# A graph network's aggregation: the guard on the counts as a sum by ScalarE's copy, and a signal of their own for the targets' one-hots

## The diff under test

ScalarE's copy of the counts now also writes its sum over the free dimension into `cnt_tops`, and VectorE's maximum and its semaphore are gone. The guard thus compares sums with 256 where it compared maxima. VectorE's first one-hots of a task, those of the targets, raise a semaphore of their own, `targets_built`. TensorE waits for it ahead of the row sums; its wait for all one-hots of the task moves from the task's start to the counts.

```diff
+        ctx.enter_context(nc.allow_low_precision(reason="sums of counts are whole numbers, refused from 256 on"))
...
+        targets_built = sem("targets_built")
...
-        counts_maxed = sem("counts_maxed")
...
                 act.wait_ge(task_used, c + 1)
                 if not first:
                     act.wait_ge(counts_stored[s], 16 * half_c)
-                    act.wait_ge(counts_maxed, c - 1)
-                act.activation(cnt[:, s, :], ps[:, 4, 0:CNT], ACT.Copy).then_inc(counts_copied, 1)
+                act.activation(cnt[:, s, :], ps[:, 4, 0:CNT], ACT.Copy, accum_out=cnt_tops[:, ds(c, 1)])\
+                   .then_inc(counts_copied, 1)
...
                 if gathers:
                     dve.tensor_tensor(oh_dst[:, s, :, :], iota_ps[:, 0:WINDOW].unsqueeze(1).to_broadcast([P, TILES, WINDOW]),
-                                      adj[:, at].unsqueeze(2).to_broadcast([P, TILES, WINDOW]), ALU.is_equal)
+                                      adj[:, at].unsqueeze(2).to_broadcast([P, TILES, WINDOW]), ALU.is_equal)\
+                       .then_inc(targets_built, 1)
...
-            def largest(c, s):
-                dve.wait_ge(counts_copied, c + 1)
-                dve.tensor_reduce(cnt_tops[:, ds(c, 1)], cnt[:, s, :], AX.X, ALU.max).then_inc(counts_maxed, 1)
...
-                if not isinstance(c, int) or c > 0:
-                    largest(c - 1, (n + 1) % 2)
...
-                dve.wait_ge(counts_maxed, SUPERS)
+                dve.wait_ge(counts_copied, SUPERS)
...
                 if not isinstance(o, int) or o > 0:
                     pe.wait_ge(sums_copied, o)
+                pe.wait_ge(targets_built, o + 1)
                 for k in range(0, TILES, 2):
...
                     pe.wait_ge(agg_added, added)
+                pe.wait_ge(onehots_built, c + 1)
                 for k in range(TILES):
                     last = pe.matmul(ps[:, 4, 0:CNT], oh_lo[:, s, k, :], oh_key[:, s, k, :], start=(k == 0), stop=(k == TILES - 1))
...
-                pe.wait_ge(onehots_built, c + 1)
                 for m, x in early[:1]:
                     windows_of(d, m, x)
...
                     o = GATHERED + i
-                    pe.wait_ge(onehots_built, SUPERS - 3 + i + 1)
                     sums_of(o, i % 2, o // 2, i % 2)
```

More of the change, by code:

```diff
@@ L1604, in _ @@
                 add(o - 1, supertile_of(SPARSE - 1, UNITS - 1))
-                largest(LAST - 3, 1)
                 build(LAST, 0, LAST)
@@ L1608, in _ @@
                 take_rows(ROUNDS, TAIL)
-                largest(LAST - 2, 0)
                 out_of(UNITS - 2)
@@ L1613, in _ @@
                 add(o + 1, LAST - 1)
-                largest(LAST - 1, 1)
                 add(o + 2, LAST)
-                largest(LAST, 0)
                 for b in range(BATCHES):
```

## The program it belongs to

```python
edge_index = jnp.stack([src, dst])
h = jnp.maximum(_layernorm(x, axis=-1), 0.0)
# layer 1 (dense network on nodes, messages summed by target)
h0 = relu(h @ pre_w1 + pre_b1) @ pre_w2 + pre_b2
msg = relu(h0[src] @ conv_w + conv_b)
agg = segment_sum(msg, dst, num_segments=12500)
out = relu(concatenate([h0, agg], -1) @ post_w1 + post_b1) @ post_w2 + post_b2
x = x + tanh(out)
# layer 2
h = jnp.maximum(_layernorm(x, axis=-1), 0.0)
tmp = take(take(h, dst), dst)
return x + segment_sum(tmp, src, num_segments=12500)
```

## Where the time went without the edit

| | before |
|---|---|
| time, median of 3 runs | 3500.75 us (3495.33 to 3505.66) |
| profiled execution, time | 3496.03 us |
| profiled execution, span | 3494.0 us |
| TensorE matmul (PE) busy | 2849.0 us, 82% |
| TensorE weight load (PEld) busy | 2176.6 us, 62% |
| VectorE (DVE) busy | 2800.0 us, 80% |
| ScalarE (ACT) busy | 1502.7 us, 43% |
| GpSimd (POOL) busy | 2441.7 us, 70% |
| mean granted TensorE clock | 0.899 |
| HBM traffic | 231 GB/s over the span |

### Its profile

How to read it: one execution, slowest core, us unless ns; L and a number is a source line. 1 busy time by engine, 2 the same in 40 slices (tenths; PEclk the granted TensorE clock), 3 DMA queues, 4 the chain that set the end, 5 groups by cost and what they waited for, 6 DMA issues and landing times.

```text
span 3494.0 us, 80957 instructions
## 1 busy us (share of the span) xinstructions
PE 2849.0 (82%) x28955; PEld 2176.6 (62%) x28968; DVE 2800.0 (80%) x3728; ACT 1502.7 (43%) x2114; POOL 2441.7 (70%) x2566
## 2 busy tenths in 40 slices
PE   7946677789889888888888888798898887987775
PEld 5834455567666676667666576676676665765554
DVE  6978766679878888888988888898888888667764
ACT  3522334345455455455445454454454554441111
POOL 3247777777777776777777777777777776777773
PEclk9967888889999999999999999999999999998657
DMA  7346777788788788888888888888888887887675
GB/s 186 145 126 165 222 230 233 214 249 265 231 253 270 226 272 250 234 261 272 238 251 250 237 258 261 242 266 240 247 264 238 253 262 225 264 269 188 178 183 135
DMA packets 425274, 808.34 MB, mean 231 GB/s; under 512 B 250354, under 2 KB 251634, under 8 KB 424224
## 3 DMA queue, kind: packets, MB, share of 16 engines
q0 software_dynamic: 162432, 497.45, 48.8%
q1 hardware_dynamic: 248677, 304.78, 29.3%
q10 hardware_dynamic: 13776, 0.81, 0.3%
HBM read 750.42 MB, written 54.99 MB: 231 GB/s over the span
## 4 chain that ended last, share of the span: by engine, by line
PE 28%; DVE 21%; POOL 15%; DMA 15%; issue 14%; ACT 4%; DVEq 3%; SPq 0%; POOLq 0%; ACTq 0%
POOL gat_f L818 15%; PE ps L1802 11%; DMA gat_f<-msg_table,idx 9%; DVE onehots L1375 8%; PE ps L1776 4%; DMA over<-msg_table 4%; PE ps L1753 4%; DVE onehots L1373 2%; ACT over L936 2%; DVEq L1384 2%; PE ps L1788 2%; DVE over L1408 2%; PE ps L1765 2%; DVE over L1406 1%; PE ps L1869 1%
## 5 line engine op out<-in xcount | busy, mean ns | idle before, releaser
L818 POOL DMA_INDIRECT gat_f<-msg_table,idx x2520 | 2389.7, 948 | 945.1 <-issue 702.8
L1375 DVE TENSOR_TENSOR onehots<-ps,key 128x2352 bf16<-128x2352 f32 x403 | 1045.8, 2595 | 0.0
L1802 PE MATMUL ps<-over 128*128 128x272 bf16 x6468 | 867.4, 294 | 126.1 <-ACT over L936 78.3
L1802 PEld LDWEIGHTS ps<-over 128*128 128x128 bf16 x6468 | 656.5, 103 | 303.4 <-ACT over L936 79.4
L1753 PE MATMUL ps<-gat_f,onehots 128*64 128x256 bf16 x7560 | 571.3, 297 | 303.4 <-DMA gat_f<-msg_table,idx 238.4
L936 ACT ACTIVATE over<-over 128x1088 bf16<-128x1088 uint8 (+1 forms) x308 | 696.2, 2260 | 11.7 <-issue 10.1
L1753 PEld LDWEIGHTS ps<-gat_f,onehots 128*64 128x64 bf16 x7560 | 415.1, 118 | 435.2 <-issue 324.4
L926 ACT ACTIVATE over<-ps 128x392 uint8<-128x392 f32 x748 | 370.6, 495 | 733.7 <-PE ps L1788 729.8
L1776 PE MATMUL ps<-onehots 128*128 128x294 bf16 x3224 | 547.8, 319 | 36.8 <-DVE over L1386 34.3
L1386 DVE TENSOR_TENSOR over<-ps,over 128x128 f32 x315 | 90.6, 288 | 564.0 <-PE ps L1765 501.7
L1373 DVE TENSOR_TENSOR onehots<-ps,slo 128x1024 bf16<-128x1024 f32 x403 | 488.9, 1213 | 4.9 <-DVE over L1420 3.6
(11 more groups left out here) (225 smaller groups left out, 1882.8 us busy)
## 6 DMA issues: line engine op xcount, KB each, us to landing
over<-msg_table SPq DMA_DIRECT2D x154, 768.0 KB
over<-msg_table SPq DMA_DIRECT2D x154, 576.0 KB
gat_f<-msg_table,idx POOLq DMA_INDIRECT x2520
count_table<-cnt SPq DMA_DIRECT2D x403, 73.5 KB
c_batch<-count_table SPq DMA_DIRECT2D x154, 178.5 KB
msg_table<-onehots SPq DMA_DIRECT2D x24, 768.0 KB, 3.2
packed_list<-packed_list SPq DMA_DIRECT2D x7, 362.5 KB, 6.4
over<-count_table SPq DMA_DIRECT2D x2, 955.5 KB
```

The lines of the kernel that those rows point to most:

```text
L818: pool.indirect_dma_start(gat[:, i % 2 * TILES + k, :], None, msg_table, bass.IndirectOffsetOnAxis(ap=idx[:, i, k:k + 1], axis=0))\
L1375: dve.tensor_tensor(oh_key[:, s, :, :], iota_ps.unsqueeze(1).to_broadcast([P, TILES, CNT]), key[:, at].unsqueeze(2).to_broadcast([P, TILES ...
L1802: last = pe.matmul(ps[:, 1 + half, 0:2 * SLOTS], rows_in[:, q % 2, j, at:at + P], staged[:, q % 2, j, :], start=(q == 0 and j == 0 and par ...
```

## Expected

GpSimd's own gather time, 3153 of 3236 us, was taken to bound the kernel, leaving 83 us. 3500.75 - 27 (about a third of the 83) + 5 (the sum's price) = 3479 us, range 3445 to 3503 us.

## Timing with the edit

Run time stayed within half a per cent, down by 0.31%.

| | before | after |
|---|---|---|
| median of 12 executions each | 3499.29 us | 3490.39 us |
| ratio, 95% interval | | 0.9969, 0.9954 to 0.9984 |
| profiled execution: span | 3494.0 us | 3490.4 us |
| VectorE busy | 2800.0 us | 2654.1 us |
| ScalarE busy | 1502.7 us | 1539.9 us |

A forecast was written before the change was run, and what follows sets the result against it.

The forecast's parts named there:

- The pace: GpSimd's gathers: 2520 x 1.251 = 3153 of 3236 us are its own, so faster VectorE or TensorE returns at most 83 us.
- The step that failed: TensorE's row sums start before the widest one-hots are done; of 42.8 us waits some move to the counts; buffers free earlier.
- the relief of VectorE: 403 maxima of 0.450 us leave VectorE, 181 us; much only lengthens its 501.7 us wait for TensorE's turned sums.
- The term that was too large: GpSimd's waits for TensorE to free gather buffers: about a third of the 83 us returns, 27 us.
- The price of the sum: ScalarE's copy also gives its sum: up to half of 0.415 us over 76 turns, at most 16 us; 5 us taken.
- The rival in the prediction: The sum delays the counts' bank release in most of 403 tasks by 0.2 us, 80 us: 3530 us; chance of slower 0.13.

The follow-up runs named there:

- the signal alone: Kernel before plus targets_built and the moved TensorE waits, the maximum staying on VectorE: 3493.00 us against 3493.27 us, ratio 0.9998.
- the guard's move alone: Changed kernel with TensorE's wait for all one-hots back at the task's start, no targets_built: ratio to before 0.9948 (3471.97 us), again 0.9946 (3481.28 us).
- the guard's move alone, without the sum: The guard's move alone with the sum left out of ScalarE's copy, so nothing is guarded: 3483.56 us against 3497.14 us of before, ratio 0.9957.
- after, without the sum: Changed kernel with the sum left out of ScalarE's copy, so nothing is guarded: 3469.21 us, ratio to before 0.9940.
- dense product with two parts of three: Changed kernel with the rows' third part loaded but not multiplied in TensorE's dense product: 3451.20 us against 3500.57 us of before, ratio 0.9872.
- dense rows loaded with two parts of three: Changed kernel loading two of three parts of the dense rows, TensorE multiplying an old third: 3442.25 us against 3500.57 us of before, ratio 0.9827.
- seven gathers of eight: Changed kernel without one gather of each task from the third gathered task on, TensorE summing old rows: 3281.96 us against 3500.57 us of before, ratio 0.9382.

## Looking back

### Why the prediction was right in direction and range, and too large in size

**The pace, rightly named: the gathers.** The prediction said that GpSimd issues gathers almost without a pause (2520 x 1.251 = 3153 us of 3236 us), so that only the rest of 83 us can come back to a faster VectorE or TensorE. With 313 of the 2520 gathers left out, and all other engines' work kept, the changed kernel took 3281.96 us against 3500.57 us of before, 219 us less, ratio 0.9382. That is not only the 62 MB that these gathers would have moved: with 70 MB of other rows not loaded and all gathers kept the ratio was 0.9827. TensorE's granted clock rose with it, from 0.900 to 0.923, as it waited 102.1 us for gathered rows instead of 241.8, so part of the 219 us may be TensorE's own. The traces show it in another way too, from the first gather's start to the last's, and what of the span lies outside of it:

| profiled kernel | gathers, first to last start | rest of the span | GpSimd's waits for TensorE |
|---|---|---|---|
| before | 3235.4 us | 258.6 us | 113.1 us |
| the signal alone | 3235.5 us | 260.2 us | 103.3 us |
| after | 3230.9 us | 259.5 us | 105.3 us |
| after, profiled once more | 3211.2 us | 260.7 us | 74.9 us |
| the guard's move alone | 3207.9 us | 257.1 us | 77.0 us |
| the guard's move alone, profiled once more | 3230.8 us | 260.0 us | 96.0 us |
| the guard's move alone, without the sum | 3204.8 us | 261.2 us | 83.7 us |
| after, without the sum | 3201.6 us | 257.1 us | 70.8 us |
| dense product with two parts of three | 3186.2 us | 257.8 us | 57.7 us |
| dense rows loaded with two parts of three | 3180.9 us | 260.6 us | 44.5 us |
| seven gathers of eight | 3012.6 us | 259.6 us | 282.9 us |

The rest of the span is 257 to 261 us in every kernel: all that any of them gained was gained in the stretch of the gathers. With eight gathers to a task none got below 3180 us there, near GpSimd's own 3153 us, not even with 165 us off TensorE's busy time. The Trainium skill, in Perfetto Trace Analysis, section DMA Instruction — SWDGE (GPSIMD), says that such an instruction's interval in the profile ends when the descriptors are built and not when the data has moved. The trace agrees: with one gather of eight left out, a landing that it dates comes 3.1 us after the gather's issue, where the interval has a median of 0.947 us.

**The main cause of the outcome: VectorE was relieved, and VectorE did not set the pace.** Its busy time fell by 146 us (2800.0 to 2654.1), and its wait for the sums that TensorE turns grew by 121 us (501.7 to 623.1). What came back shows in the stretch of the gathers, where GpSimd's waits for TensorE to free a buffer are shorter than before in every kernel of the table with all gathers (44.5 to 105.3 us, were 113.1). With only the maximum replaced by ScalarE's sum the kernel measured 0.9948 (0.9927 to 0.9969) and 0.9946 (0.9923 to 0.9969), with only the new signal 0.9998 (0.9974 to 1.0023): the gain is the guard's, that is the 403 maxima that VectorE no longer takes. The prediction put these at 403 x 0.450 = 181 us. They were worth 146 us, 0.36 us each, because in the trace of before the next VectorE instruction mostly starts 0.37 us after the maximum does, before its 0.450 us have passed.

**The step that failed: that the new signal helps.** The prediction counted both the relief of VectorE and the new signal toward TensorE freeing buffers earlier. With the signal TensorE's row sums no longer wait until VectorE has built the widest one-hots, those of the keys, and this wait of 42.8 us did go. The time did not: the signal alone measured 0.9998 (0.9974 to 1.0023), and side by side the whole change took 3476.30 us and the guard's move alone 3481.28 us, with overlapping intervals. A gain from the signal of a few us is not excluded by these. TensorE runs in a fixed order and its waits together were 563.8 us with the signal alone where they had been 567.7 us; two executions of the changed kernel have 578.5 and 558.5 us. Its rows (us, in one execution each):

| profiled kernel | row sums, for the widest one-hots | counts, "issue" and one-hots | row sums, "issue" | dense product, for its rows |
|---|---|---|---|---|
| before | 42.8 | none | 17.3 | 47.7 |
| the guard's move alone | 26.6 | none | 29.6 | 65.0 |
| the guard's move alone, profiled once more | 18.9 | none | 33.7 | 58.5 |
| the signal alone | none | 10.0 | 29.5 | 73.0 |
| after | none | 9.6 | 31.6 | 97.5 |
| after, profiled once more | none | 7.7 | 30.3 | 67.4 |
| after, without the sum | none | 7.3 | 32.3 | 50.1 |

Each kernel with the signal has 7 to 10 us of such waits at the counts, and none without it has them. The waits for dense rows range from 50.1 to 97.5 us with the signal and from 47.7 to 65.0 us without it, and by 30 us between two executions of one kernel, so that they do not show where the 42.8 us went. The guard's move alone cuts the wait for the widest one-hots to 18.9 to 26.6 us, which leaves the signal less to take. The longer "issue" stands in every row but the first, with the signal or without it, and its reason stays open.

**The term that was too large: the share of the lost time that returns.** A third of 83 us, 27 us, was forecast, less 5 us for the sum: 22 us, a ratio of 0.9938. Measured was 11 us (0.9969, interval 0.9954 to 0.9984), which excludes it, and in a second comparison 16 us (0.9953 of 3497.14 us, interval 0.9935 to 0.9971; the medians lie 21 us apart), which does not. So the forecast gain was twice the measured one in the first comparison and a third more than that in the second. The share was a guess, and the traces cannot give it: in the first execution GpSimd's waits for TensorE fell by 7.8 us, in the same kernel traced once more they were 38.2 us below before, and its span was 3471.9 us where it had been 3490.4 us. From one execution to the next this wait moves by as much as the change moves it, so a share of it could not be read from one trace of before.

**The price of the sum: smaller than could be measured.** The prediction took 5 us, at most 16, for ScalarE's copy giving its sum. The accumulator read is a second instruction of 0.197 us, close to the half of the copy that was assumed. It starts before the copy's interval ends, though, so ScalarE's busy time grew by 37.2 us, 0.09 us for each of 403, and TensorE's waits for the copy grew by 7.8 us (39.4 to 47.2, 76 times), 0.10 us each, where the bound of 16 us took 0.2. Without the sum the guard's move alone took 3483.56 us against 3481.28 us with it, measured side by side; the changed kernel without the sum had 0.9940 (0.9920 to 0.9960) where with it it had 0.9953 (0.9935 to 0.9971) in another comparison. No effect can be told from none.

The rival in the prediction, that the read delays the counts' bank in most tasks and the time ends at 3530 us, has the read's length right (0.2 us) and its place wrong: the turn of the sums waited for the copy in 76 of its 315 times, as before, since TensorE mostly has other work between the counts and the turn. Its sum is also not carried through: 80 us more and the 27 us that the prediction itself gives back would end at 3554 us.

The Trainium skill, in ScalarE activation tables: per-element evaluation and per-set limits, section What a function is on this engine, says that the results are added into an accumulator of the engine. The trace fits this: the copy's median is 416 ns after 415 ns, and what is added is the instruction that reads the accumulator.

What stays open is how much of the gain hangs on the waits for dense rows. They took 97.5 us in the changed kernel and 67.4 us when it was traced once more, and 65.0 and 58.5 us with the guard's move alone; that the signal lengthens them is not shown. With a third of those rows' bytes not loaded the time was 3442.25 us, ratio 0.9827, so these waits matter.

### What to carry to other kernels

When one engine's instructions follow one another at a fixed interval through almost the whole stretch, count its own time first (instructions times duration plus gap): what any other engine's relief can bring is bounded by the rest. Here the bound was 83 us, and two comparisons of the change gave 11 and 16 us of it. Work taken from an engine with hundreds of microseconds of waits returns mostly as longer waits; look for the one wait that connects it to the pacing engine. Letting one step of a fixed order start earlier helps only if the steps behind it do not then wait instead. What an instruction's removal frees is the distance to the next one's start and not its listed duration, where the two overlap. Before a row of waits of one trace is explained, look at the same row in a second trace of the same kernel.

### What the runs showed of the hardware

- A sum written by ScalarE's copy does not lengthen the copy (0.415 and 0.416 us). It adds an instruction ACTIVATION_READ_ACCUMULATOR of 0.197 us for one number per partition, which overlaps with the copy's end, so that ScalarE's busy time grew by 0.09 us each. The maximum on VectorE over the same 128x294 had a duration of 0.450 us, and without it VectorE's busy time fell by 0.36 us each.
- Loading 70 MB less of 750 MB read, with every engine's work kept, took 48 us off the changed kernel's first result (3490.39 to 3442.25 us, in different comparisons), more than the change itself, though the packets rose from 425278 to 523198. The transfers' share of time between 1000 and 2500 us only fell from 0.87 to 0.83.
- With a third of the dense products gone the mean granted clock of TensorE fell from 0.900 to 0.868, and the products that stayed took longer, those of the dense part 303 ns in the mean instead of 292, those of the counts 330 instead of 317. So 33% fewer dense products, a third of 861.4 us, saved only 165 us of busy time (2839.1 to 2674.3 us).
